# Reordering VectorE's work in a two-layer kernel: two output additions behind the next slot's SiLU, both score halves ahead of the taps

**Profiler page.** How to read it: one execution, slowest core, us unless ns; L and a number is a source line. 1 busy time by engine, 2 the same in 40 slices (tenths; PEclk the granted TensorE clock), 3 DMA queues, 4 the chain that set the end, 5 groups by cost and what they waited for, 6 DMA issues and landing times.

```text
span 1953.7 us, 27327 instructions
## 1 busy us (share of the span) xinstructions
PE 1838.7 (94%) x9452; PEld 1412.3 (72%) x9452; DVE 1363.7 (70%) x1908; ACT 1171.9 (60%) x2386; POOL 774.7 (40%) x693
## 2 busy tenths in 40 slices
PE   3899996999999999999999999999999999996787
PEld 2687885777777777787777777777777777774343
DVE  6654444778778776877787778768786877774655
ACT  3443444767666766767686668666766767672231
POOL 1830122346335623552463346335624543232211
PEclk9899998999999999999999999999999999997888
DMA  3233442344234423442353244234423432222001
GB/s 84 76 102 117 129 125 86 103 132 154 81 114 132 146 87 124 127 132 82 120 161 98 89 139 151 87 119 132 148 66 124 150 110 93 88 79 85 1 0 43
DMA packets 172617, 205.82 MB, mean 105 GB/s; under 512 B 11602, under 2 KB 116434, under 8 KB 172371
## 3 DMA queue, kind: packets, MB, share of 16 engines
q1 hardware_dynamic: 172498, 204.32, 33.5%
HBM read 200.35 MB, written 3.93 MB: 105 GB/s over the span
## 4 chain that ended last, share of the span: by engine, by line
PE 74%; DVE 10%; issue 7%; ACT 4%; POOL 2%; DMA 1%; SPq 1%; DVEq 0%; POOLq 0%; ACTq 0%
PE PS L1198 21%; PE PS L1252 17%; PE PS L1208 14%; PE PS L1241 8%; PE PS L1157 7%; DVE acc L889 4%; PE PS L1166 3%; PE PS L1219 2%; DVE total L934 2%; ACT acc L594 1%; DVE E L904 1%; POOL small L348 1%; POOL lstat L499 1%; DVE xb L808 1%; PE PS L1229 1%
## 5 line engine op out<-in xcount | busy, mean ns | idle before, releaser
L889 DVE SCALAR_TENSOR_TENSOR acc<-PS,par_all,acc 128x510 f32<-128x510 f32 (+2 forms) x480 | 355.9, 741 | 219.1 <-ACT acc L594 217.3
L614 ACT ACTIVATE E<-csb,bias_t 128x256 f32<-128x256 f32 (+1 forms) x1024 | 381.0, 448 | 95.8 <-PE PS L1241 89.2
L317 POOL TENSOR_TENSOR wo_lo<-wo_raw,wo_hi 128x512 fp32r<-128x512 f32 x128 | 164.2, 1283 | 508.0 <-ACT wo_hi L638 508.0
L904 DVE TENSOR_TENSOR E<-E,cbm 128x768 f32<-128x768 f32 x256 | 295.3, 1159 | 0.0
L1198 PE MATMUL PS<-xn_hi,wx_hi 128*128 128x512 f32 x640 | 267.7, 418 | 15.1 <-DVE acc L889 13.5
L1198 PE MATMUL PS<-xn_lo,wx_hi 128*128 128x512 f32 x640 | 252.3, 394 | 0.0
L1198 PE MATMUL PS<-xn_hi,wx_lo 128*128 128x512 f32 x640 | 251.6, 393 | 0.0
L335 POOL TENSOR_TENSOR sqsum<-sqsum,sq 128x512 f32<-128x512 f32 x112 | 147.4, 1316 | 179.2 <-ACT sq L633 177.7
L1208 PE MATMUL PS<-xn_hi,wg_hi 128*128 128x512 f32 x512 | 210.2, 410 | 0.0
L1241 PE MATMUL PS<-E,xT 128*64 128x256 f32 (+1 forms) x2048 | 199.2, 334 | 7.7 <-DVE E L904 6.9
L1252 PE MATMUL PS<-wo_hi,yn_hi 128*128 128x512 f32 x512 | 203.5, 398 | 3.1 <-POOL wo_lo L317 3.1
(11 more groups left out here) (169 smaller groups left out, 3406.8 us busy)
## 6 DMA issues: line engine op xcount, KB each, us to landing
csb<-cs_rows SPq DMA_DIRECT2D x128, 768.0 KB, 5.1
wo_raw<-out_wT_in SPq DMA_DIRECT2D x128, 256.0 KB, 2.7
wx_raw<-in_wT_in SPq DMA_DIRECT2D x80, 256.0 KB, 2.9
wg_raw<-in_wT_in SPq DMA_DIRECT2D x64, 256.0 KB, 2.9
xb_raw<-gate_wT_in SPq DMA_DIRECT2D x28, 256.0 KB, 2.9
xb_raw<-up_wT_in SPq DMA_DIRECT2D x28, 256.0 KB, 3.3
dw_raw<-down_wT_in SPq DMA_DIRECT2D x28, 256.0 KB, 2.7
total<-hid_in SPq DMA_DIRECT2D x2, 1024.0 KB, 6.9
```

Of the source, the lines that this page charges most:

```text
L317: nc.gpsimd.tensor_tensor(lo, value, hi.bitcast(F32), ALU.subtract).then_inc(done, 1)
L614: a = nc.scalar.activation(E[:, c % 2, b, h, ROWS[s]], csb[:, c % 2, h, b, ROWS[s]], ACT.Exp, bias=bias_t[:, 4 * (d % 2) + 2 * b + s, GH * ...
L889: nc.vector.scalar_tensor_tensor(out=dst, in0=by_batch(PS[:, BX, :])[:, :, 0:SEQ - k], scalar=tap_par(d, t, 3 - k), in1=dst, op0=ALU.mult, ...
L904: nc.vector.tensor_tensor(E[:, c % 2, b], E[:, c % 2, b], m, ALU.mult).then_inc(S["sc_done"], 1)
```

**Starting point.**

| what | value |
|---|---|
| median of 3 runs | 1952.84 us (1950.63 to 1955.27) |
| the profiled execution | 1955.5 us, span 1953.7 us |
| mean granted TensorE clock | 0.972 |
| TensorE matmuls busy | 1838.7 us, 94% |
| VectorE busy | 1363.7 us, 70% |
| ScalarE busy | 1171.9 us, 60% |
| GpSimd busy | 774.7 us, 40% |
| chain that ended last, shares | TensorE 74%, VectorE 10%, issue 7%, ScalarE 4% |

**Computes.**

```python
xn   = layernorm(x)
proj = xn @ in_proj_w.T
gate, xBC, dt = split(proj, [8192, 8192 + 10240])
xBC  = silu(causal_conv(xBC, conv_w, taps=4) + conv_b)
x, Bm, Cm = split(xBC, [8192, 8192 + 1024])
# per head: the decay matrix times C B^T, times x
scores = einsum('bchn,bshn->bhcs', Cm, Bm) * tril(exp(cs_c - cs_s)) * dt_s
y    = einsum('bhcs,bshp->bchp', scores, x) + x * D
yg   = y * silu(gate)
rstd = rsqrt(mean(yg ** 2, over the 1024 channels of a group) + 1e-5)
out  = (yg * rstd * norm_w) @ out_proj_w.T
x    = x + out + ffn(xn)
# then layer 1: a small four-deep network and a masked linear layer
```

**Modification.** In slot c = 1 (q=3) two of the four output additions are taken out; they are done at the end of slot c = 2 (q=4), after its SiLU. In slot c = 2 both halves of the scores of tile 1 are made ahead of the taps; in the slots after it the order stays.

```diff
                         if after_first:
                             add_out(o, e, 0)
                             add_out(o, e, 1)
-                        tap(d, q, 1)
-                        if after_first:
-                            add_out(o, e, 2)
-                        tap(d, q, 2)
-                        if after_first:
-                            add_out(o, e, 3)
-                        tap(d, q, 3)
+                        for n in (1, 2, 3):
+                            tap(d, q, n)
                         gate(d, c)
                     else:
                         y_sum(d, c - 2)
                         gated(d, c - 2)
                         scores(d, c - 1, 0)
+                        if c == 2:
+                            scores(d, c - 1, 1)
                         tap(d, q, 1)
                         low_y(d, c - 2)
                         tap(d, q, 2)
-                        scores(d, c - 1, 1)
+                        if c > 2:
+                            scores(d, c - 1, 1)
                         tap(d, q, 3)
                         gate(d, c)
                     silu(d, q)
+                    if c == 2 and after_first:
+                        add_out(o, e, 2)
+                        add_out(o, e, 3)
```

**Forecast.** The prediction took TensorE to bound the kernel from first pair to last. Fifteen stops cost 10.4 us, less 2.4 us taken off, gives 8.0 us won: 1945.0 us, range 1940.5 to 1950.0.

**After the run.** New time over old: 0.9946, so faster.

The changed kernel takes 1942.05 us (median of 7 runs, 1939.05 to 1946.77), the kernel before 1952.84 us (7 runs, 1950.63 to 1956.41). The ratio is 0.9946, with a 95% interval of 0.9930 to 0.9963: 10.8 us less, where 8 were forecast.

The account below looks back on a forecast made before the run.

Parts of the forecast that it names:

- the stop and its place: Slot q=4, every pair after the first: TensorE idle ahead of the second eight matmuls, 15 times, 6.9 us in all.
- its price: Each stop in slot q=4 costs 0.69 us, 0.46 us idle plus 0.23 us; fifteen stops cost 10.4 us.
- 2.4 us taken off again: Taken off for 0.2 us left of each odd pair's stop and 0.1 us lost in some odd pairs, slot q=5.
- which part does it: Second half made right after the first removes even pairs' stop; without slot q=3's two additions, work comes a little earlier.
- the rival: Pushed-back slot q=5 makes the next projection wait 1.0 us in all fifteen pairs; about 1957.5 us, chance 0.05 for slower.

**Why the prediction was right, and where a term was off.**

**The main cause.** TensorE is the engine that bounds this stage. In slot 4 of every pair after the first it stopped in the middle of the sixteen diagonal products, because VectorE made the second half of the scores late. The change removes that stop: TensorE stood idle 15 times there, 6.9 us in all, and no such wait is left. The 14 pairs between the second and the last take 1263.8 us where they took 1274.3. Those 10.4 us and the 0.56 us of the last pair account for the 10.8 us by which the kernel became faster.

**Right: the stop and its place. Near: its price.** The prediction took 0.69 us a stop, the mean idle time of 0.46 us and 0.23 us more, since in the profile a matmul's modelled end reaches into the wait; 15 x 0.69 = 10.4 us. Matmul against matmul it was 0.58 us in an even pair (d even, the first half of the tokens) and 0.96 us in an odd one (second half, where GpSimd splits weights at that time), and 0.56 us in the last pair, in whose slot 4 it splits none. The 0.23 us were read in an even pair and are too little for an odd one. Over all 15 stops that is 11.3 us, 0.9 more than forecast. That 10.4 us also came out for the 14 pairs is chance: it is the sum of 10.8 us won and 0.4 us lost to a wait in another slot that the prediction did not have.

**Wrong: 2.4 us taken off again.** The prediction let 0.2 us of each odd pair's stop stand, because the taps would end only when TensorE wants their bank for the next projection, and charged 0.1 us for slot 5, where the two additions went. Neither came. This is a term of the sum that was mis-sized: 2.4 us forecast, nothing measured. The interval of the measured gain, 7 to 14 us, holds the forecast of 8.0 us too, so that it is the traces and not the times which show this. In the odd pair that I read the last tap ends 0.17 us before the projection, as this timeline of VectorE after shows:

```profile
965.32 2.78 DVE L904 TENSOR_TENSOR E<-E,cbm 128x768 f32<-128x768 f32 x2
968.02 0.74 DVE L889 SCALAR_TENSOR_TENSOR acc<-PS,par_all,acc 128x510 f32<-128x510 f32 x1
...
969.34 1.51 DVE L889 SCALAR_TENSOR_TENSOR acc<-PS,par_all,acc 128x508 f32<-128x508 f32 x2
```

969.34 + 1.51 = 970.85, and TensorE's projection starts at 971.02. There are two reasons. The first is a reading: the prediction took the half of an odd pair at 1.92 us, but that was the first half, not the one that was moved. The half that was moved took 0.95 us before, as the timeline of VectorE before shows:

```profile
972.95 0.69 DVE L895 SCALAR_TENSOR_TENSOR xs<-thc,acc 128x512 f32<-128x512 f32 x1
...
977.76 0.74 DVE L923 SCALAR_TENSOR_TENSOR yn_lo<-PS,par_all,yn_hi 128x512 fp32r<-128x512 f32 x1
...
979.07 0.95 DVE L904 TENSOR_TENSOR E<-E,cbm 128x768 f32<-128x768 f32 x1
```

Moved behind the first, it added 2.78 - 1.92 = 0.86 us. The second reason is that without the two additions in slot 3 that slot's SiLU moved forward: before, it started at 972.95, 0.55 us after the projection of slot 4 (972.40), after at 963.33, 0.11 us ahead of it (963.44). These 0.66 us make room for most of the second half. As to slot 5: with all four additions behind the SiLU instead of two, even pairs lost nothing and odd pairs 0.65 us for 1.3 us more of additions. So the two of the change fit with about 0.7 us to spare.

**Wrong in its weight: which part does it.** The prediction gave the gain to the new order of the halves and said of the removed additions only that the work comes a little earlier. With the additions moved alone the 14 pairs were 8.05 us shorter (the kernel took 1945.2 us); with the half moved alone they were 5.5 us shorter (1946.5 us); both together 10.4 us (1941.9 to 1942.05 us). So the additions weigh more over all, by the odd pairs, where they bring 0.75 us against 0.27; in the even pairs the order of the halves alone takes the whole stop away, as the prediction said. Each alone pulls the same late piece of work forward, and only what is left of the stop can be won.

**Not seen: a second lock on the same products.** With the half moved alone, odd pairs kept most of their loss, and TensorE idled 0.57 us ahead of the first product instead of the ninth. The products also wait until `low_y`, VectorE's last operation on the tile before, has read the bank that they write. The half in front of it delays `low_y`, which ended at 974.10 while the products started at 974.20. Before the change it was close already: `low_y` ended at 977.76 + 0.74 = 978.50 and the first product started at 978.60. In the changed kernel it ends 0.15 us ahead of them (969.42 against 969.57), because the removed additions bring it forward by about as much as the half holds it back.

**Not the rival.** The way to a slower kernel was that the pushed-back slot 5 makes the next projection wait 1.0 us in all pairs. With two additions there is no such wait. With four the loss is 0.65 us, in odd pairs only, and TensorE waits for the scores, not for the projection's bank.

**What to carry to other kernels.**

Where an engine that bounds a stage stops on a late piece of another engine, count everything in front of that piece back to the last common wait: work that seems harmless one slot earlier (here two additions of 0.74 us, put between taps) can be worth more than the order of the late piece itself. Move such work to a slot where its engine waits for something else, and before doing so look for all that the bounding engine waits for there, readers of the bank it will write included. Take the price of a stop from starts of the same matmul in an undisturbed place, not from the idle time that the profile gives.

**What the runs showed of the hardware.**

A half of the scores (128x768, both inputs in SBUF) takes 0.95 us when GpSimd rests and 1.86 to 1.93 us in the rows read where it splits weights at the same time (the longest of the trace after is 2.02 us); two halves in a row take 1.82 us in an even pair and 2.78 us in an odd one, where GpSimd is done before the second begins. The taps, with one tensor input in PSUM, take 0.73 to 0.75 us in all their 480 instances. The Trainium skill, "SBUF — State Buffer", section "Who interferes with whom", says that a VectorE instruction with two SBUF inputs contends with a GpSimd instruction that reads SBUF, and that one with at most one SBUF input, outside the perf modes with two ports, does not. The traces agree on both: a tap from 976.87 us took 0.75 us in the middle of an addition of GpSimd (976.25 to 977.88), and so did the one from 885.93 us of the trace before, with GpSimd at rest.

The same program started its first pair with the clock at 1.2 GHz for different stretches in different executions: in the stretch from 309 to 317 us the granted clock was 0.50 in one trace and 0.74 in the other, and the second pair's products of B and C started at 409.49 us in one profile of the changed kernel and at 414.11 in another. More than half of these 4.6 us goes with the slower clock: 1.6 us lie in the twelve projection matmuls of slot 3 and 1.0 us between the first projection after the idle time and the first products of B and C. That is more than the difference between some of the experiments. The length of the 14 later pairs, at a granted clock of 1.00 in every trace, repeated to 0.01 us and told the kernels apart.
